# A Householder tridiagonalization on four engines: ScalarE's pair as one operation, another order on TensorE, two filler pieces in place of three

## The edit

ScalarE's two scaled copies become one, of two neighbouring columns, into a panel buffer that is one column wider; VectorE reads the second of them there. The product of line 1819 stands ahead of the product of line 1816 with three and four blocks too. With one block left, TensorE forms the pivot element first, then the rows, then the pivot row of this same reflection, which stood at the end of the reflection before; VectorE waits for the pivot row there. With four blocks, a pause takes two half pieces where it took three.

```diff
-ROOM = ((3, 0), (3, 0), (3, 0), (2, 0))
+ROOM = ((2, 0), (3, 0), (3, 0), (2, 0))
...
-        SO = sb("SO", [P, KB, NS])
+        SO = sb("SO", [P, KB, NS + 1])
...
                 pe.wait_ge(S["x_ready"], r)
+                if k == KB - 1:
+                    pivot_element(r, j, k)
+                    if j > 0:
+                        pe.wait_ge(S["zu_ready"], r - 1)
                 for b in range(k, KB):
...
                 m.then_inc(S["row_ps"], 1)
-                mm(ps[:, 1, 0:1], spread(XYEG[:, r % 2], k, 2), SI[:, k, 0, 2 * j:2 * j + 1],
-                   start=True, stop=True).then_inc(S["coef_ps"], 1)
+                if k < KB - 1:
+                    pivot_element(r, j, k)
+                elif j > 0:
+                    pivot_row(r)
                 pause(r, 0)
...
+                if (r + 1) // P == KB - 1:
+                    pe.wait_ge(S["e_ready"], r + 1)
                 mm(ps[:, 1, 1:2], spread(XYEG[:, r % 2], k, 2), XYEG[:, r % 2, k, 3:4], start=True, stop=True).then_inc(S["pivot_ps"], 1)
                 pause(r, 1)
-                if (r + 1) % PANEL > 0 and r + 1 < N - 1:
+                if (r + 1) % PANEL > 0 and r + 1 < N - 1 and (r + 1) // P < KB - 1:
                     pivot_row(r + 1)
+
+            def pivot_element(r, j, k):
+
+                mm(ps[:, 1, 0:1], spread(XYEG[:, r % 2], k, 2), SI[:, k, 0, 2 * j:2 * j + 1],
+                   start=True, stop=True).then_inc(S["coef_ps"], 1)
...
-                fn(sz[:, k:KB].unsqueeze(2), SI[:, k:KB, 0, 2 * j + 1:2 * j + 2], ACT.Copy, scale=PQ[:, r % 2, 2:3])
-                fn(SO[:, k:KB, 2 * j + 1:2 * j + 2], SI[:, k:KB, 0, 2 * j:2 * j + 1], ACT.Copy, scale=PQ[:, r % 2, 2:3])\
+                fn(SO[:, k:KB, 2 * j + 1:2 * j + 3], SI[:, k:KB, 0, 2 * j:2 * j + 2], ACT.Copy, scale=PQ[:, r % 2, 2:3])\
                     .then_inc(S["scaled"], 1)
...
-                if nb < 3:
-                    dve.wait_ge(S["dots_ps"], r)
-                    m_uy = ch.mark(stt(uy, mu, y1, xy, ALU.mult, ALU.subtract))
+                dve.wait_ge(S["dots_ps"], r)
+                m_uy = ch.mark(stt(uy, mu, y1, xy, ALU.mult, ALU.subtract))
                 dve.wait_ge(S["scale_ready"], r)
                 m_uy = ch.mark(tt(tsc[:, 14:16], own, ns.broadcast_to([P, 2]), ALU.mult))
-                if nb > 2:
-                    dve.wait_ge(S["dots_ps"], r)
-                    m_uy = ch.mark(stt(uy, mu, y1, xy, ALU.mult, ALU.subtract))
...
+                dve.wait_ge(S["g_ps"], pivots(r))
                 if not known:
-                    dve.wait_ge(S["g_ps"], pivots(r))
                     if r > 1:
                         dve.wait_ge(S["so_done"], r - 1)
```

More of the change, by code:

```diff
@@ L337, in build @@
         ymn = sb("ymn", [P, KB])
-        sz = sb("sz", [P, KB])
         jk = sb("jk", [P, 2, KB])
@@ L1758, in reflect @@
                 x, next4, mask = SI[:, k:KB, 0, 2 * j], SI[:, k:KB, :, 2 * j + 2], column(below, k, r)
-                y, e, xb, yb, szv = XYEG[:, r % 2, k:KB, 1], XYEG[:, r % 2, k:KB, 2], xm[:, k:KB], ymn[:, k:KB], sz[:, k:KB]
+                y, e, xb, yb, szv = XYEG[:, r % 2, k:KB, 1], XYEG[:, r % 2, k:KB, 2], xm[:, k:KB], ymn[:, k:KB], column(SO, k, 2 * j + 2)
                 n2, x1 = ps[:, 0, c + n:c + n + 1], ps[:, 1, 0:1]
```

## The program it belongs to

```python
h = relu(layernorm(x)); x = x + L0(h)      # 8 Euler steps, weights from adj
h = relu(layernorm(x)); x = x + L1(h)      # U of eigh(L_norm), see below
h = relu(layernorm(x)); x = x + L2(h)      # two linear maps with batch norms
h = relu(layernorm(x)); x = x + L3(h)      # two graph products, then LSTMs over windows

def L1(features, A):
    ...
    _, U = jnp.linalg.eigh(L_norm)         # 512 x 512
    agg = jnp.einsum('mn,bnd->bmd', U.T, features)
    out = jax.nn.relu(agg @ W1 + b1) @ W2 + b2
    return jnp.einsum('nm,bmd->bnd', U, out)
```

## Where the time went without the edit

| | us |
|---|---|
| median of three runs | 3958.34 (3941.43 to 3967.08) |
| the profiled execution | 3942.42 |
| its span | 3940.4 |
| VectorE busy | 2967.6 (75%) |
| TensorE busy, matmul | 2820.6 (72%) |
| ScalarE busy | 1013.3 (26%) |
| GpSimd busy | 817.8 (21%) |
| span of the stretch 400 to 700 with four blocks | 300, 64 reflections |

### Profiler output for the unedited kernel

The page is one execution under the profiler, slowest core; times in us unless marked ns, Lnnn a source line. Parts: engine busy times, 40 slices in busy tenths (PEclk is TensorE's granted clock), DMA queues, the critical chain, the costliest instruction groups (busy, mean ns, idle before and its releaser), DMA issues.

```text
span 3940.4 us, 69222 instructions
## 1 busy us (share of the span) xinstructions
PE 2820.6 (72%) x20902; PEld 1912.1 (49%) x20902; DVE 2967.6 (75%) x18125; ACT 1013.3 (26%) x3729; POOL 817.8 (21%) x3348
## 2 busy tenths in 40 slices
PE   2899999888888989899996201122024199889999
PEld 1677777777777777555553101021011044344454
DVE  6777788888888887888888788899999922432454
ACT  0222222232232222222221100000001033534654
POOL 0122222222222222223332322332111000000110
PEclk7789999999999897999997555566567599989999
DMA  2000000000000000000000000000000000000001
GB/s 108 2 2 2 2 2 2 2 2 2 2 2 2 2 2 2 2 2 2 2 2 1 0 0 0 0 0 0 0 0 0 0 0 22 0 1 0 0 0 43
DMA packets 3687, 21.27 MB, mean 5 GB/s; under 512 B 496, under 2 KB 624, under 8 KB 2160
## 3 DMA queue, kind: packets, MB, share of 16 engines
q1 hardware_dynamic: 3312, 16.85, 1.1%
HBM read 12.66 MB, written 4.19 MB: 4 GB/s over the span
## 4 chain that ended last, share of the span: by engine, by line
DVE 47%; PE 35%; issue 6%; POOL 6%; ACT 4%; DMA 1%; DVEq 0%; POOLq 0%; SPq 0%; ACTq 0%
DVE H L2057 6%; PE ps L1104 4%; DVE jq L1631 4%; PE ps L746 3%; PE ps L738 3%; POOL step L1151 3%; PE ps L1111 3%; DVE H L1631 2%; POOL C L1152 2%; ACT sz L1406 2%; DVE PQ L1809 2%; PE ps L688 2%; DVE SO L1838 2%; DVE XYEG L1787 2%; ACT SO L1407 1%
## 5 line engine op out<-in xcount | busy, mean ns | idle before, releaser
L1151 POOL TENSOR_SCALAR step<-XYEG,PQ 128x8 f32<-128x8 f32 (+3 forms) x510 | 159.3, 312 | 1129.0 <-DVE PQ L1809 1129.0
L746 PE MATMUL ps<-C 128*32 128x131 f32 (+39 forms) x10200 | 375.3, 277 | 15.7 <-DVE C L1826 14.3
L1406 ACT ACTIVATE sz<-C,PQ 128x4 f32<-128x4 f32 (+3 forms) x510 | 151.5, 297 | 784.0 <-POOL C L1152 784.0
L738 PE MATMUL ps<-eye,same 128*128 128x384 f32 x766 | 342.1, 529 | 0.0
L1390 ACT ACTIVATE tsc<-tsc 128x1 f32<-128x1 f32 x510 | 103.5, 203 | 707.4 <-DVE tsc L1770 707.4
L746 PEld LDWEIGHTS ps<-C 128*32 128x32 f32 x10200 | 254.0, 114 | 53.6 <-DVE C L1826 19.6
L1631 DVE CUSTOM_DVE_ANT_0 jq<-SO,ps,C 128x10 f32<-128x10 f32 (+14 forms) x1199 | 220.1, 228 | 54.9 <-DVE SO L1838 2.0
L755 PEld LDWEIGHTS ps<-dots,C 128*128 128x128 f32 x1020 | 168.5, 198 | 186.5 <-DVE dots L1631 102.0
L768 PE MATMUL ps<-C,XYEG 128*128 128x2 f32 (+1 forms) x958 | 185.0, 269 | 101.2 <-POOL C L1152 98.9
L2057 DVE RECIPROCAL H<-H 128x8 f32<-128x8 f32 (+8 forms) x81 | 242.3, 2992 | 2.8
L768 PEld LDWEIGHTS ps<-C,XYEG 128*128 128x128 f32 x958 | 152.9, 196 | 184.7 <-POOL C L1152 183.4
(11 more groups left out here) (538 smaller groups left out, 7451.3 us busy)
## 6 DMA issues: line engine op xcount, KB each, us to landing
out_x<-X SPq DMA_DIRECT2D x8, 512.0 KB, 3.0
X<-in_x SPq DMA_DIRECT2D x2, 1280.0 KB, 20.7
X<-in_x SPq DMA_DIRECT2D x1, 1536.0 KB, 17.0
eye<-in_eye SPq DMA_DIRECT2D x1, 1026.0 KB, 9.4
WK<-in_adj SPq DMA_DIRECT2D x1, 1024.0 KB, 5.0
adjT<-in_adjT SPq DMA_DIRECT2D x1, 1024.0 KB, 7.0
WK<-in_below SPq DMA_DIRECT2D x1, 1024.0 KB, 11.2
V<-in_wih SPq DMA_DIRECT2D x1, 1024.0 KB, 4.8
```

The lines of the kernel that those rows point to most:

```text
L738: mm(ps[:, 7, 0:n], ident, eye[:, 0, 0:n], start=True, stop=True)
L746: m = mm(ps[q * QUAD:(q + 1) * QUAD, 0, 0:c + n], SI[:, b, 0, 2 * j:2 * j + 1].broadcast_to([P, QUAD]), AS[:, b, q, k * QUAD:P + n], start ...
L1151: step(g_.tensor_scalar(step2[:, k:KB, :], this[:, :, 2:4], PQ[:, r % 2, 1:2], None, ALU.mult))
L1406: fn(sz[:, k:KB].unsqueeze(2), SI[:, k:KB, 0, 2 * j + 1:2 * j + 2], ACT.Copy, scale=PQ[:, r % 2, 2:3])
```

## Timing with the edit

Run time went down by 1.4%.

The changed kernel takes 3899.39 us (median of four runs, 3897.89 to 3913.83) against 3957.32 us: a ratio of 0.986, 95% interval 0.9839 to 0.9882, so 55 us faster by the ratio (58 us between the medians). The forecast was 3904 us. The total was met; some of the parts it was made of were not, as the experiments show. A stage's length is taken between the starts of VectorE's operation that writes `PQ` from `tsc` (line 1809 before), which comes once in each of the 510 reflections: from that of the stage before's last reflection to that of its own last one, in us, from one profile of each kernel.

The account below looks back on a forecast made before the run. Each reflection loops through four engines: VectorE, held by ScalarE, binds with three and two blocks, TensorE with four. The terms -46 + 4 - 20 + 8 = -54 us give 3904 us, range 3865 to 3940.

Parts of the forecast that it names:

- The pair: With three and two blocks, VectorE's copy comes 0.18 us sooner per reflection once ScalarE does one operation: 46 us gained.
- The pair with four blocks: With four blocks TensorE binds; ScalarE's merged operation helps little there, since the rows come last.
- Two Euler pieces in place of three with four blocks: With four blocks, removes VectorE's wait for dots, about 20 us; pieces running into the two-block stage cost 4 us.
- The new order on TensorE with one block: With one block, takes back ScalarE's 0.19 us wait and loses 0.06 us per reflection, x 127, 8 us.
- The bracket's first term moved ahead on VectorE: On VectorE, the earlier bracket term is worth under 0.1 us and mostly lies off the loop.

## Afterwards

### Why the total was right and some of its parts were not

The main cause of the gain is ScalarE's pair of scaled copies made one operation: the kernel before with that alone takes 3869.07 us, a ratio of 0.9779, 88 us faster. VectorE's next step waited for the second of two operations of 0.3 us each in every reflection with three, two and one block. The two other active parts work against it. Fewer Euler pieces in the four-block stage, alone, cost 20 us (3978.21 us, ratio 1.0051), and the new order in the one-block stage costs 13 us (3886.71 us without it, 3899.39 with it). -88 + 20 + 13 = -55 us, which is the measured gain within the spread of the runs.

**The pair, forecast at 46 us for three and two blocks: right in mechanism, too small.** The saving was taken as 0.18 us for each of 256 reflections, from the earlier end of ScalarE's work. With the pair alone the stages with three and two blocks became 26 and 39 us shorter. Per undisturbed reflection the saving was 0.15 to 0.16 us, a little under the forecast. What was not in the sum is that TensorE ran at a granted clock of 0.98 in the two-block stage with the pair and of 0.91 before, and that VectorE's wait for TensorE's dot products there fell from 21.6 to 3.6 us. Whether the shorter reflections themselves keep the clock up was not separated.

**The pair with four blocks, forecast to help little: right.** That stage went from 616.5 to 612.6 us with the pair alone, less than one profile can tell in it; the rows end last there.

**Two Euler pieces in place of three with four blocks, forecast at 20 us gained and 4 lost: this step failed, and it has the wrong sign.** It read VectorE's wait for the dot products behind three pieces, 9.9 us in 64 reflections, as a gain. With the pieces changed alone that wait did fall, from 35.4 to 19.0 us between 100 and 700 us, but the wait for the rows that TensorE forms rose from 31.4 to 37.2 and the clock in the stage went from 0.91 to 0.86, so the stage won 7 us. The 111 pieces that moved on lengthened the two-block stage by 32 us, not by 4: the forecast had no term for the clock, which fell there from 0.91 to 0.82. Within the whole change, putting three pieces back gives a ratio of 0.9803 for 0.986, about 23 us less.

**Where those microseconds went is shown for the changed kernel.** The pieces now run out within a panel update, and the rest of its pauses and two reflections behind it have neither pieces nor fillers. The clock fell there to 1.2 GHz for 78.5 us, and reflections took 5.0 to 5.2 us. Filling these pauses with products removed the stretch, took the two-block stage from 479.9 to 456.2 us and the whole kernel to a ratio of 0.9798, as much as three pieces give back. Whether the pauses of the update or of the two reflections set it off was not separated. Two such reflections alone need not cost this much: with three pieces they lie just ahead of a panel update with filled pauses, and the clock was low for 10.2 us. The forecast's match for the four-block stage (19.1 us for 20) is therefore no evidence: kernels with two pieces there took 597 to 615 us and kernels with three 609 to 617.

**The new order on TensorE with one block, forecast to take back the pair's gain there and 0.06 us a reflection more: right, in size and cause.** The mean reflection within a panel went from 2.825 to 2.889 us. Against the old order with the pair (2.757 us) the cost is 0.13 us: the rows start 0.09 us later, since the pivot element stands ahead of them and needs x, and VectorE waits some 0.04 us for the pivot row that now comes behind them (0.29 us from its first reading of the rows to the pivot column, 0.25 in the old order).

**The bracket's first term moved ahead on VectorE, forecast at next to nothing: right.** With it in its old place the kernel takes 3898.27 us, for 3899.39.

So the forecast of 3904 us came close by luck: a gain that was put some 40 us too low met a cost of 20 us that was taken for a gain of 16.

### What to carry to other kernels

An engine that is 26% busy can hold the whole loop: look at what ends the wait in one turn of the loop, and join its small operations, which cost here 0.28 to 0.30 us whether for one column of the matrix or two. When work that fills TensorE's pauses is moved, follow it to its new end and see what pauses are left empty there, those of a panel update too, and what comes behind them: two empty reflections met 10.2 us at half the clock where a filled update followed, and 78.5 us where the next update was fourteen reflections off. And when a change has several parts, price them by running them alone: stage totals that match a forecast can be sums of errors.

### What the runs showed of the hardware

After a panel update and a reflection with empty pauses TensorE fell to 1.2 GHz at 1612.8 us and stayed there for 78.5 us, to 1691.3 us, although the profile has it busy for all 50.00 us from 1650 to 1700. The thrown-away products that are meant to hold the clock took 1.63 us a pair at half of it for 0.89 us and then bound the loop themselves. The clock came back in the next panel update, just ahead of reflection 384, whose operation on VectorE that writes `PQ` starts at 1694.0 us; so it did in the three other kernels that left the same pauses empty (with the pieces changed alone at 1779.6 us, in the changed kernel with TensorE's old order at 1694.8 and with the bracket's old place at 1689.3). That the update is what brings it back was not tested. The Trainium skill's TensorE: Matmul & The Clock Gate, Part 1, says that "the default state is throttled, and activity releases the throttle". The fall after the idle pauses agrees with that; the long busy stretch at half the clock does not, and there the measurement decides.
